# Column sums of the attention weights: order of the matmuls, start of the accumulation, and place of the first call

### Which function is being tuned?

```python
att = softmax(scores, axis=-1)                       # causal, (b, H, L, L)
awc = att.reshape(b, H, r, seg, L) * exp(index_decays)[None, :, None, :, None]
pcs = awc.sum(axis=-2)                               # column sums over the rows of each segment
_, outs = lax.scan(step, zeros, moveaxis(pcs, 2, 0)) # carry * mega + s
w = moveaxis(outs, 0, 2); w = w / (w.sum(-1, keepdims=True) + 1e-5)
kv = einsum('bhrs,bshd,bshe->brhde', w, k, v)        # w weights k and v by segment
out_lin = einsum('brlhd,brhde->bhrle', qc, kv)
y = tw * out_t + (1 - tw) * out_lin                  # out_t: softmax over the last two segments only
# layer: x + (y @ Wc.T) * silu(ffn(layernorm(x)))
```

### What was edited?

The matmul of zeros and its tile go; the first column-sum matmul of each group starts the accumulation instead. Within a call, a group's matmuls are sorted by their number of columns and the four groups take turns. In TensorE's table call 0 moves from tick 138 of its own head to tick 12 of the next, directly before call 1, and the transpose `T` 0 moves behind score piece 21. (`cols_of` gives the number of columns of a unit.)

```diff
 def pcs_table():
...
-    return out
+    return deal(out)
...
+def cols_of(u):
+    return 128 * u[4] if u[1] in (0, 1) else (128 if u[1] == "odd" else 64)
...
+def deal(units):
+    out = []
+    for q in range(4):
+        left = [sorted((u for u in units if u[0] // 4 == q and u[2] == g), key=lambda u: -cols_of(u)) for g in range(4)]
+        while any(left):
+            for g in range(4):
+                if left[g]:
+                    out.append(left[g].pop(0))
+    return out
...
+PCS_BEGIN = [min(x for x, u in enumerate(PCS) if u[2] == g) for g in range(4)]
...
-PE_STEPS = (... (11, 0, "S", 2), (12, 1, "pcs", 1), (14, 0, "S", 3), ...
+PE_STEPS = (... (11, 0, "S", 2), (12, 1, "pcs", 0), (12, 1, "pcs", 1), (14, 0, "S", 3), ...
...
-            ... (129, 1, "y", 0), (130, 0, "T", 0),
-            (131, 0, "S", 21), (135, 0, "S", 22), (138, 0, "pcs", 0), (139, 0, "S", 23))
+            ... (129, 1, "y", 0), (131, 0, "S", 21),
+            (131, 0, "T", 0), (135, 0, "S", 22), (139, 0, "S", 23))
...
-            t.matmul(self.ps_m, self.zero_sb, self.T4[:, 0:512], start=True, stop=False)
...
-            mm = t.matmul(dst, self.Call[:, c0:c0 + 32], src, start=False, stop=x == PCS_END[g],
+            mm = t.matmul(dst, self.Call[:, c0:c0 + 32], src, start=x == PCS_BEGIN[g], stop=x == PCS_END[g],
                           tile_position=(0, 32 * g))
```

More of the change, by code:

```diff
@@ L101 @@
         DN += [(o, 6 * q + k) for k in range(6)]
-PE_STEPS = ((8, 0, "S", 0), (9, 0, "S", 1), (11, 0, "S", 2), (12, 1, "pcs", 1), (14, 0, "S", 3), (19, 1, "pcs", 2),
+PE_STEPS = ((8, 0, "S", 0), (9, 0, "S", 1), (11, 0, "S", 2), (12, 1, "pcs", 0), (12, 1, "pcs", 1), (14, 0, "S", 3), (19, 1, "pcs", 2),
             (19, 1, "pcs", 3), (23, 0, "S", 4), (24, 1, "wmm", 0), (31, 1, "T", 1), (41, 0, "S", 5), (41, 0, "S", 6),
@@ L258, in _alloc_sbuf @@
         self.neg_sb = A("neg_sb", [128, SEG], BF16)
-        self.zero_sb = A("zero_sb", [128, 128], BF16)
         self.tw_col = A("tw_col", [128, 1], F32)
@@ L410, in pool_program @@
         s = self.sem
-        g.memset(self.zero_sb, 0.0).then_inc(s["su_p"], 1)
         g.memset(self.Call, 0.0).then_inc(s["su_p"], 1)
@@ L1239, in dve_main @@
         if b == 0:
-            v.wait_ge(s["su_p"], 2)
+            v.wait_ge(s["su_p"], 1)
         for i in range(NR):
@@ L1566, in pe_main @@
             t.wait_ge(s["cl"], 16 * 9)
-            t.wait_ge(s["su_p"], 2)
+            t.wait_ge(s["su_p"], 1)
         t.wait_ge(s["qkm"], 64 * (b + 1))
```

### What did one profiled run look like?

One profiled execution on the slowest core, in us unless ns is written; L12 is line 12 of the kernel. 1 busy time (PEld: TensorE's weight loads), 2 busy tenths in 40 slices (PEclk: granted clock), 3 DMA queues, 4 the chain that ended last, 5 costly groups with the idle time before them and its releaser, 6 DMA issues.

```text
span 2259.7 us, 59943 instructions; the slowest of 8 cores (2231.8 to 2259.7 us)
## 1 busy us (share of the span) xinstructions
PE 2072.8 (92%) x20751; PEld 1105.0 (49%) x21120; DVE 1658.4 (73%) x3399; ACT 1265.9 (56%) x3171; POOL 207.9 (9%) x282
## 2 busy tenths in 40 slices
PE   3898898989999999999869989999999999999995
PEld 1443454545555555545325445555555555555532
DVE  4455797869988998985444358998999899899622
ACT  2335665656766776763103257776777777677300
POOL 0000011010000001001240000000000100000134
PEclk9999999999999999999989999999999999999998
DMA  8785699966555545667896656545544553654587
GB/s 198 213 196 141 143 208 225 242 156 206 137 154 168 159 145 149 207 141 197 271 322 203 198 134 181 164 117 172 170 138 134 167 150 118 173 165 135 124 236 239
DMA packets 161764, 400.79 MB, mean 177 GB/s; under 512 B 52352, under 2 KB 68992, under 8 KB 159744
## 3 DMA queue, kind: packets, MB, share of 16 engines
q1 hardware_dynamic: 139776, 317.24, 47.0%
q0 software_dynamic: 13696, 52.44, 12.5%
q10 hardware_dynamic: 8000, 27.27, 3.7%
HBM read 329.76 MB, written 109.05 MB: 194 GB/s over the span
## 4 chain that ended last, share of the span: by engine, by line
PE 78%; DMA 12%; issue 3%; DVE 3%; ACT 1%; SPq 1%; ACTq 0%; DVEq 0%; POOLq 0%; POOL 0%
PE ps_xy L1759 26%; PE ps_xy L1777 14%; PE ps_s L1639 7%; PE ps_s L1525 6%; PE ps_pm L1706 6%; PE ps_xy L1546 4%; PE ps_pm L1668 3%; PE ps_xy L1525 3%; DMA pool<-wguT 2%; DMA pool<-x 2%; PE ps_s L1494 2%; DMA pool<-yD 2%; PE ps_pm L1678 1%; DMA scr_gu<-pool 1%; PE ps_pm L1639 1%
## 5 line engine op out<-in xcount | busy, mean ns | idle before, releaser
L1759 PE MATMUL ps_xy<-pool 128*128 128x512 bf16 x2880 | 751.0, 381 | 40.8 <-DMA pool<-wguT 14.3
L1283 DVE TENSOR_REDUCE nm<-ps_s 128x1 f32<-128x1024 f32 (+5 forms) x512 | 513.3, 1008 | 103.6 <-PE ps_s L1639 102.6
L1010 ACT ACTIVATE pool<-ps_s,nm 128x1024 bf16<-128x1024 f32 (+5 forms) x512 | 484.9, 949 | 181.5 <-DVE nm L1283 177.5
L1759 PEld LDWEIGHTS ps_xy<-pool 128*128 128x128 bf16 x3072 | 282.3, 98 | 327.1 <-issue 57.7
L1777 PE MATMUL ps_xy<-pool 128*128 128x512 bf16 x1452 | 368.7, 382 | 15.3 <-DMA pool<-wdT 5.7
L1387 DVE TENSOR_TENSOR pool<-pool 128x1024 bf16<-128x1024 bf16 (+7 forms) x768 | 369.3, 524 | 9.5 <-PE ps_pm L1706 7.2
L1639 PE MATMUL ps_s<-pool 128*128 128x512 bf16 (+3 forms) x930 | 247.8, 351 | 4.4 <-ACT pool L1010 1.6
L1777 PEld LDWEIGHTS ps_xy<-pool 128*128 128x128 bf16 x1536 | 142.1, 98 | 162.3 <-issue 22.7
L1706 PEld LDWEIGHTS ps_pm<-pool 128*128 128x128 bf16 x4352 | 163.8, 98 | 58.9 <-issue 0.8
L995 ACT ACTIVATE pool<-ps_s,nm 128x128 bf16<-128x128 f32 x512 | 179.9, 379 | 15.7 <-PE ps_pm L1668 15.0
L1070 ACT ACTIVATE pool<-ps_xy 128x512 f32<-128x512 f32 x192 | 114.8, 598 | 114.8 <-PE ps_xy L1759 104.8
(11 more groups left out here) (119 smaller groups left out, 2459.9 us busy)
## 6 DMA issues: line engine op xcount, KB each, us to landing
pool<-scr_gu SPq DMA_DIRECT2D x168, 512.0 KB, 4.1
pool<-scr_wd SPq DMA_DIRECT2D x56, 768.0 KB, 7.6
pool<-qtD SPq DMA_DIRECT2D x64, 256.0 KB, 7.1
pool<-x SPq DMA_DIRECT2D x64, 256.0 KB, 10.0
out<-pool ACTq DMA_DIRECT2D x64, 256.0 KB, 7.3
pool<-wguT POOLq DMA_DIRECT2D x24, 512.0 KB, 10.7
scr_gu<-pool SPq DMA_DIRECT2D x24, 512.0 KB, 12.4
pool<-x ACTq DMA_DIRECT2D x20, 512.0 KB, 9.8
```

The costliest lines, as they stand in the source:

```text
L1010: a.activation(out=self.E[:, e0:e0 + w], in_=self.ring[sl][:, 0:w], func=AF.Exp, bias=self.nm[hp][:, j:j + 1], accum_out=self.acc[hp][:, j ...
L1283: ch.did(v.tensor_reduce(out=self.nm[n % 2][:, j:j + 1], in_=self.ring[sl][:, 0:w], axis=AXX, op=ALU.max, negate=True), s["mx"], NPC * n + ...
L1759: mm = t.matmul(self.ps_x if part == 0 else self.ps_y, self.wgu[U % NWG][:, 1024 * part + 128 * dc:1024 * part + 128 * dc + 128], self.xb[ ...
```

### What were the times without the change?

| | us |
|---|---|
| three runs | 2259.8, 2260.0, 2553.39 |
| median | 2260.0 |
| profiled execution: span of its slowest core | 2259.7 |
| all cores of that execution | 2231.8 to 2259.7 |
| one head, from its matmul of zeros (519.26) to the next head's (569.05) | 49.8 |

### Did it help?

Slower: a run takes 1.6% more time than it did.

The changed kernel took 2297.0 us (median of four runs, 2291.4 to 2300.4). Its ratio to the kernel before is 1.0159, 95% interval 1.014 to 1.0177: about 36 us slower, where 16 us less had been forecast.

The account below looks back on a forecast made before the run. TensorE was taken to bound the steady stretches. Savings of 0.85 us a head, 0.55 after what is given back, make 18 us over 32 heads, 16 with less for the first heads: 2244 us, 2226 to 2263 8 times in 10.

Parts of the forecast that it names:

- TensorE bounds the kernel in the steady heads: Steady stretches: TensorE is busy 96 to 98%, so time taken off its queue should mostly come off the end.
- Dealing the matmuls to the four groups in turn: Column sums on TensorE: about 3.5 us a head now, perhaps 2.3 us needed with uneven groups; dealing saves 0.4 us.
- Removing the zeros: The multiplication by zeros holds TensorE's queue 0.31 us; without it a head saves 0.3 us.
- Joining two calls: First and second column-sum calls run together: one change of array shape fewer saves 0.15 us a head.
- the first exp of the next head would wait for the moved call: It overwrites what that call reads; its score slot comes free about 0.3 us after TensorE reaches the product needing it.
- the list of what is given back: The late first exp's wait, with window exps' shift absorbed by idle ScalarE, leaves 0.55 of 0.85 us a head.
- The way to the other side: Late first exp delays windows, sums' copy-out and next score pieces: stall 1.5 us a head, 0.65 us lost, 2281 us.

### Why was the prediction wrong?

The main cause: the change moved work out of a stretch of TensorE's queue that covered a chain on another engine. A head is one round of the main stage, about 50 us; its scores come in 24 pieces, numbered 0 to 23, which share three PSUM buffers with eight transposes called T 0. At the end of a head, ScalarE copies out T 0, then the attention output, then writes the exp of score piece 20, in that order. Piece 22 needs the buffer of T 0, and piece 23 that of piece 20. TensorE can place score piece 22 only 1.93 us, and piece 23 only 3.51 us, after it starts T 0; both numbers are the same, within 0.01 us, in every trace where the piece waits, head after head of the steady stretches. Before, they came 1.96 and 4.07 us after T 0. The change put T 0 behind piece 21 and took the zeros and the first column-sum call from between pieces 22 and 23; now TensorE stands still for 0.63 us before piece 22 and 0.51 us before piece 23, and loses 0.21 us at a feed-forward product whose tanh comes late (this last reading rests on the order of events alone). With the move of T 0 alone in the kernel before, the head grew from 49.79 to 50.40 us and the time by 0.68% (interval 0.48 to 0.89%). With both moves undone and the rest of the change kept, the head took 49.57 us and the time was 0.22% below before (interval 0.02 to 0.41%). The changed kernel, with 51.04 us a head, is 1.59% slower.

Point by point:

- That TensorE bounds the kernel in the steady heads held for the loss: what was lost on its queue came out at the end, 1.25 us a head over 32 heads, 40 us, against about 36 us measured. For savings it has a limit: with half of the columns left out of the column sums over the exps, the sums took 0.96 us less a head, but the head only 0.54 us, since 0.43 us were lost at a feed-forward product that now waited for VectorE.
- Dealing the matmuls to the four groups in turn was to save 0.4 us a head: this step failed. It saved nothing; alone, it left the head at 49.79 us. The bound, about 2.3 us with uneven groups, was right, the present cost was not: the sums were put at about 3.2 us a head without the multiplication by zeros, and they took 0.72 + 0.72 + 1.33 = 2.77 us (calls 0 and 1 each, calls 2 and 3 together). Recorded durations had been added that run on under the next matmul, a gap of 0.16 us had been counted that was the turn of a feed-forward product missing from the records, and the sum of the rows, 3.42 us with the zeros, had been rounded up to 3.5. The fullest group's columns are 4 x 1408 at 2.4 GHz, 2.35 us; the rest, 0.42 us, is the same with half of the columns, 0.13 us for a single call and 0.16 us for two that follow each other.
- Removing the zeros was to save 0.3 us a head. 0.22 us were measured, with dealing, which by itself moved nothing; 0.09 us of the 0.31 were a lead, the extra time before the first 32-column matmul behind a full-width product, which stayed.
- Joining two calls, one change of array shape fewer, was to save 0.15 us. The joined call takes 1.33 us where the two took 0.72 each, and needs one lead of 0.09 us instead of two: 0.20 us. So 0.42 us were saved instead of 0.85.
- That the first exp of the next head would wait for the moved call and hold up a score slot by 0.3 us held: 0.36 us at piece 3. With the moved call placed ahead of the first score piece that wait was gone, and the head was 0.15 us shorter than with the joined calls (T 0 in its old place both times): the 0.36 us less the 0.20 us that joining saves.
- The step that decided the sign, and failed, was the list of what is given back. It held one wait, at the place that the call moved to. The place that it left, and the later T 0, were not priced, and they cost 0.63 + 0.51 + 0.21 = 1.35 us a head. The sum then closes: -0.42 saved, +0.36 and +1.35 waited, 1.29 us, against 1.25 us measured.
- The way to the other side that was named gave 2281 us by a delay handed on from the first exp to the later exps and score pieces. The kernel did end on that side, further off, but mostly by another road: with that wait removed and T 0 back in its place, the head was still 0.68 us longer than with the call in its old place as well.

### What carries over to other kernels?

Before moving a step in a queue, ask what it covers where it stands: follow each later slot or buffer of that engine back to what frees it, and compare that chain's length with the work that will be left in front of it. A step that frees something through another engine's ordered queue should stay early; "one product later" cost 0.6 us a head here. Take the cost of a group of matmuls on TensorE from its first start to the start of what follows, with the number of records checked, and compare it with its bound before promising a gain from a better order.

### What did the runs show of the hardware?

Matmuls that use 32 columns of the array each run side by side in four groups: a pair of calls with 9,728 columns takes 1.33 us, where one after another at 0.216 us for 512 they would need 4.1 us. The time is that of the fullest group, 2816 columns at 2.4 GHz (granted clock 1.00 in these stretches), and 0.16 us, whether the matmuls come in the old or in the dealt order; with 1664 columns in the fullest group the pair took 0.85 us, again 0.16 us more than the columns need. Each such call starts 0.09 us after the full-width product before it has had its turn. The Trainium skill, page "TensorEngine Tiling (Array Packing)", section "Key Properties", says that tiles operate independently and that a change of the tiling mode drains the engine; the trace agrees with the first, and the lead of 0.09 us fits the second, though no run here isolates it.

With half of the columns of the sums over the exps left out, 62 matmuls took 0.85 us, 13.7 ns from one start to the next on average. The Trainium skill, page "TensorE: Matmul & The Clock Gate", section "Wait — 56ns, not 53.3ns?", has starts never closer than about 25 ns however small the matmul; over four groups side by side the traces show less on average, 21.5 ns with all columns and 13.7 ns with half, and the measurement decides here.
